# Attention on 64x64 tiles of the PE array, in six beats per key chunk, with the denominators summed in tiles and GpSimd doing part of the sums

**Profile.** How to read it: one execution, slowest core, us unless ns; L and a number is a source line. 1 busy time by engine, 2 the same in 40 slices (tenths; PEclk the granted TensorE clock), 3 DMA queues, 4 the chain that set the end, 5 groups by cost and what they waited for, 6 DMA issues and landing times.

```text
span 970.1 us, 32593 instructions; the slowest of 8 cores (964.7 to 970.1 us)
## 1 busy us (share of the span) xinstructions
PE 932.2 (96%) x12524; PEld 381.3 (39%) x12524; DVE 758.8 (78%) x1095; ACT 627.6 (65%) x739; POOL 27.4 (3%) x54
## 2 busy tenths in 40 slices
PE   2999999999999999999999999999999999999997
PEld 1443333333333333333333333333333333444443
DVE  3858879996788898889887887888888888742577
ACT  1666776775777777777777777777777776033322
POOL 0000000000000000000000000000000000100500
PEclk9999999999999999999999999999999999999999
DMA  8588797763111121120112110211110111542694
GB/s 199 163 226 256 237 293 208 232 223 104 35 31 38 34 57 46 45 44 27 45 46 45 47 46 24 48 43 46 35 46 24 46 46 46 157 126 67 196 314 164
DMA packets 30710, 100.71 MB, mean 104 GB/s; under 512 B 3680, under 2 KB 3680, under 8 KB 30304
## 3 DMA queue, kind: packets, MB, share of 16 engines
q1 hardware_dynamic: 20800, 75.56, 24.7%
q0 software_dynamic: 5152, 14.68, 7.1%
q10 hardware_dynamic: 4608, 8.39, 2.3%
HBM read 96.52 MB, written 8.39 MB: 108 GB/s over the span
## 4 chain that ended last, share of the span: by engine, by line
PE 90%; DVE 4%; DMA 2%; issue 2%; ACT 1%; DVEq 0%; SPq 0%; ACTq 0%
PE PS L342 41%; PE PS L338 15%; PE PS L472 13%; PE PS L456 13%; PE PS L371 3%; PE PS L490 2%; DMA arena<-xP 2%; PE PS L413 2%; PE PS L394 1%; ACT arena L560 1%; PE PS L404 1%; DVE arena L718 1%; DVE arena L683 0%; DVE arena L713 0%; DVE arena L707 0%
## 5 line engine op out<-in xcount | busy, mean ns | idle before, releaser
L560 ACT ACTIVATE arena<-PS 128x1024 bf16<-128x1024 f32 x512 | 496.2, 1022 | 198.8 <-PE PS L456 198.8
L342 PE MATMUL PS<-arena 128*32 128x512 bf16 x7552 | 450.2, 380 | 1.1 <-DVE arena L667 1.1
L342 PEld LDWEIGHTS PS<-arena 128*32 128x32 bf16 x7552 | 204.8, 97 | 204.0 <-issue 1.8
L456 PE MATMUL PS<-arena 64*128 64x512 bf16 x1024 | 155.7, 381 | 2.8 <-ACT arena L560 2.6
L472 PE MATMUL PS<-arena 128*32 128x512 bf16 x2048 | 157.6, 384 | 0.2 <-DVE arena L707 0.2
L338 PE MATMUL PS<-arena 128*128 128x512 bf16 x672 | 151.3, 379 | 0.0
L713 DVE TENSOR_TENSOR arena<-arena 128x1024 bf16<-128x1024 bf16 x200 | 136.1, 680 | 0.4 <-ACT arena L560 0.4
L702 DVE SCALAR_TENSOR_TENSOR arena<-arena 128x1024 bf16<-128x1024 f32 x64 | 82.2, 1284 | 34.4 <-PE PS L338 24.8
L338 PEld LDWEIGHTS PS<-arena 128*128 128x128 bf16 x672 | 65.6, 98 | 79.5 <-issue 0.7
L667 DVE TENSOR_SCALAR arena<-PS,arena 128x512 bf16<-128x512 f32 x96 | 71.5, 745 | 20.7 <-PE PS L342 19.9
L718 DVE TENSOR_TENSOR arena<-arena 128x1024 bf16<-128x1024 bf16 x100 | 69.0, 690 | 7.8
(11 more groups left out here) (51 smaller groups left out, 446.3 us busy)
## 6 DMA issues: line engine op xcount, KB each, us to landing
arena<-w1b SPq DMA_DIRECT2D x16, 1024.0 KB, 7.5
arena<-w1b SPq DMA_DIRECT2D x32, 512.0 KB, 3.8
arena<-w2b SPq DMA_DIRECT2D x16, 1024.0 KB, 7.3
arena<-w2b SPq DMA_DIRECT2D x32, 512.0 KB, 3.6
arena<-xP SPq DMA_DIRECT2D x16, 512.0 KB, 4.8
arena<-xT POOLq DMA_DIRECT2D x32, 256.0 KB, 9.4
outT<-arena ACTq DMA_DIRECT2D x32, 256.0 KB, 4.1
arena<-wvb POOLq DMA_DIRECT2D x2, 1024.0 KB, 15.4
```

Source lines behind the costliest of these rows:

```text
L342: mm = e.matmul(out[32 * q:32 * q + 32, :], stationary[:, c * 128 + 32 * q:c * 128 + 32 * q + 32], moving[c], start=(first and c == 0), st ...
L456: mm = e.matmul(bank(b + hh), kb[hp % 2][rows, kc * 128:(kc + 1) * 128], rhs, start=True, stop=True, tile_position=(64 * hh, 0))
L560: e.activation(out=pt[gi % PR][:], in_=PS[:, b:b + 1024], func=AF.Exp, scale=0.125, bias=-4.0).then_inc(a_exp, 1)
```

**Starting point.**

- time, median: 969.6 us
- profiled execution: its own time, and its span: 971.67 us, 970.1 us
- spans of the 8 cores: 964.7 to 970.1 us
- busy: PE, VectorE, ScalarE, GpSimd: 932.2, 758.8, 627.6, 27.4 us
- chain that ended last: PE 90%, VectorE 4%, transfers 2%, issue 2%, ScalarE 1%
- granted TensorE clock: 0.997 to 1.0 of 2.4 GHz
- exponential of one 128x1024 tile (512 of them): 1022 ns
- first and last matmul of the scores begin at: 69.3 and 816.9 us

**Reference program.**

```python
xn = (x - mean) / sqrt(var + 1e-5)                     # x: (8, 2048, 1024)
q, k, v = (xn @ Wq.T, xn @ Wk.T, xn @ Wv.T)            # split in 16 heads of 64
attn = softmax((q @ k.T) * 64 ** -0.5 * pmask)         # pmask: 1 or sigmoid(ipw), by the index modulo 64
s = attn @ v
Wq1 = clip(round(W1 / (mean(abs(W1)) + 1e-5)), -1, 1)  # Wq2 from W2 alike; W1 is 4096 x 1024
g = silu(relu(xn @ Wq1.T + b1) @ Wq2.T + b2)
out = x + s * g
```

**Modification.** All matmuls of the attention stage go to 64x64 tiles of the PE array: two column tiles in the upper 64 rows, two in the lower. Upper and lower rows each follow their own list of beats (a beat is one pair of 512-column matmuls in each half): S is a score matmul pair, c one chunk of a unit, P one P V, D one denominator matmul. The lower half runs the units nine chunks behind the upper, so that the halves write different banks at a time, and units now go round banks 5 to 7. A key chunk takes six beats (eight in two of the sixteen), 100 beats a step. The denominator is accumulated in bank 4, between one step's P V and the next one's, from sums over four key chunks each: in every step four such quad sums over a 128x2048 tile, and two additions that join the first three (`more_sum`). VectorE does them in 25 steps; in the first seven GpSimd does three of the four quad sums and both joins, each as four 128x512 additions. ScalarE takes the logarithm straight from bank 4, on 128 partitions. The unnormalised product goes from bank 4 into its final place and is scaled there. P has eight buffers in place of six. The sums of absolute weights are taken in halves.

```diff
-PR = 6
-TR = 6
-NRAW = 7
+PR = 8
+TR = 4
+NPOOL = 7
+LAG = 9
...
+BANK = [6 + i % 2 if i < NPRE else 5 + (i - NPRE) % 3 if i < NATT else (i - NATT) % 8
+        for i in range(len(UNITS))]
...
+def beats(t):
+    i, j = divmod(t, KC)
+    one, two, three = "Sccccc", "ScccPP", "SccPPP"
+    if (i == 0 and j < 2) or (i > 0 and j in (2, 5)):
+        return one, one
+    if i > 0 and j == 3:
+        return "Sccccccc", "SccDDDDc"
+    if i > 0 and j == 4:
+        return "SccDDDDc", "Sccccccc"
+    pv = three if i > 0 and 6 <= j <= 13 else two
+    return (one, pv) if j % 2 == 0 else (pv, one)
...
+def on_pool(m):
+    return m // 4 < NPOOL and m % 4 != 3
...
+        def quad_sum(m):
+            p = 4096 * (m % 2)
+            if m >= TR:
+                e.wait_ge(p_d, m // 4)
+            e.wait_ge(a_exp, 4 * m + 4)
+            for i in range(4):
+                e.tensor_tensor(out=tt[m % TR][:, 512 * i:512 * i + 512],
+                                in0=pt[:, p + 512 * i:p + 512 * i + 512],
+                                in1=pt[:, p + 2048 + 512 * i:p + 2048 + 512 * i + 512],
+                                op=ALU.add).then_inc(g_a, 1)
+        def more_sum(itp, n):
+            e.wait_ge(g_a, 4 * POOL_SUM[4 * itp + n])
+            if n == 2:
+                e.wait_ge(g_b, 8 * itp + 4)
+            for i in range(4):
+                cols = slice(512 * i, 512 * i + 512)
+                e.tensor_tensor(out=tt[0][:, cols], in0=tt[0][:, cols], in1=tt[n][:, cols],
+                                op=ALU.add).then_inc(g_b, 1)
...
+        for itp in range(NITP):
+            if itp < NPOOL:
+                quad_sum(4 * itp)
+                quad_sum(4 * itp + 1)
+                more_sum(itp, 1)
+                quad_sum(4 * itp + 2)
+                more_sum(itp, 2)
...
+        def half(u, c, row):
+            out = bank(BANK[U_OF[u]])
+            rows = slice(row, row + 64)
+            if u[0] == "THR":
+                if row == 64 and c == 0:
+                    e.wait_ge(v_gs, u[1] + 1)
+                    e.matmul(out[:, 0:1], onesf[:], gsum[u[1]][:], start=True, stop=True).then_inc(p_u, 1)
+                return
+            if row == 64 and c == 0:
+                e.wait_ge(p_uu, UPPER_AT[u])
+            for q in range(2):
+                if u[0] == "V":
+                    col = c * T + u[1] * 128 + 64 * q
+                    stationary, moving = xn[rows, col:col + 64], wv[1][rows, c * 512:(c + 1) * 512]
+                else:
+                    w, m = operands(u)
+                    stationary, moving = w[rows, c * 128 + 64 * q:c * 128 + 64 * q + 64], m[c][rows]
+                mm = e.matmul(out[64 * q:64 * q + 64, :], stationary, moving, start=(row == 0 and c == 0),
+                              stop=(row == 64 and c == 7), tile_position=(row, 64 * q))
+            if row == 64 and c == 7:
                 mm.then_inc(p_u, 1)
+            if row == 0 and c == 7:
+                mm.then_inc(p_uu, 1)
...
+        def scores(k, hh):
...
+            out = bank(2 * (k % 2) + hh)
+            for q in range(2):
+                col = kc * 128 + 64 * q
+                mm = e.matmul(out[64 * q:64 * q + 64, :], kb[hp % 2][rows, col:col + 64], rhs,
+                              start=True, stop=True, tile_position=(64 * hh, 64 * q))
+            if hh == 1:
...
+        def pv(k, row):
...
+            first = k in BATCH
+            if row == 64:
+                if kc == 0 and itp >= 1:
+                    e.wait_ge(a_ln, itp)
+                if k == HP // 2 * TS * KC:
+                    wait_out_of_psum(e, [("V", tc) for tc in range(KC)])
+                e.wait_ge(a_exp, k + 1)
+            if first and row == 64 and kc > 0:
+                e.wait_ge(p_pv, k)
+            if first and row == 0:
+                e.wait_ge(p_pl, k + BATCH[k])
+            rows = slice(row, row + 64)
+            for q in range(2):
+                col = 128 * (hp * KC + kc) + 64 * q
+                p = 1024 * (k % PR) + 512 * q
+                mm = e.matmul(bank(4)[64 * q:64 * q + 64, :], vt[rows, col:col + 64], pt[rows, p:p + 512],
+                              start=(row == 64 and kc == 0), stop=(row == 0 and kc == KC - 1),
+                              tile_position=(row, 64 * q))
+            mm.then_inc(p_pv if row == 0 else p_pl, 1)
+        def den(itp, d, row):
+            if row == 64 and d == 0:
+                e.wait_ge(v_n, itp + 1)
+                if itp >= NPOOL:
+                    e.wait_ge(v_b, 2 * (itp - NPOOL + 1))
+                else:
+                    e.wait_ge(g_b, 8 * (itp + 1))
+                wait_quad_sum(e, 4 * itp + 3)
+            if row == 0 and d == 0:
+                e.wait_ge(p_dl, itp + 1)
+            rows = slice(row, row + 64)
+            for q in range(2):
+                col = 1024 * (d % 2) + 512 * q
+                mm = e.matmul(bank(4)[64 * q:64 * q + 64, :], ones64[rows, :], tt[3 * (d // 2)][rows, col:col + 512],
+                              start=(row == 64 and d == 0), stop=(row == 0 and d == 3), tile_position=(row, 64 * q))
+            if d == 3:
+                mm.then_inc(p_d if row == 0 else p_dl, 1)
...
+        for t in range(NHP):
+            du, dl = 0, 0
+            for up, lo in zip(*beats(t)):
+                if up == "S":
+                    scores(t, 0)
+                elif up == "P":
+                    pv(pu, 0)
+                    pu += 1
+                elif up == "D":
+                    den(t // KC - 1, du, 0)
+                    du += 1
+                else:
+                    upper_chunk(cu)
+                    cu += 1
+                if lo == "S":
...
+        def exps(k):
+            b = 1024 * (k % 2)
+            e.wait_ge(p_s, k + 1)
+            if k >= PR:
+                e.wait_ge(p_pv, k - PR + 1)
+                wait_quad_sum(e, (k - PR) // 4)
+            e.activation(out=pt[:, 1024 * (k % PR):1024 * (k % PR + 1)], in_=PS[:, b:b + 1024], func=AF.Exp,
                          scale=0.125, bias=-4.0).then_inc(a_exp, 1)
...
+            e.wait_ge(p_d, itp + 1)
+            e.activation(out=lnd[:], in_=bank(4), func=AF.Ln).then_inc(a_ln, 1)
+
+        def recip(itp):
             e.wait_ge(a_ln, itp + 1)
             if itp >= 1:
                 e.wait_ge(v_s, itp)
+            e.activation(out=rcp[:], in_=lnd[:], func=AF.Exp, scale=-1.0).then_inc(a_rc, 1)
...
-            e.tensor_reduce(out=gred[:, i:i + 1], in_=gam[i % GR][:], axis=AX.X, op=ALU.add,
-                            apply_absolute_value=True).then_inc(v_gam, 1)
+            for r in range(2):
+                e.tensor_reduce(out=gred[:, 2 * i + r:2 * i + r + 1], in_=gam[i % GR][:, 1024 * r:1024 * (r + 1)],
+                                axis=AX.X, op=ALU.add, apply_absolute_value=True).then_inc(v_gam, 1)
...
-            e.tensor_copy(out=un[itp % 2][:], in_=bank(4)).then_inc(v_n, 1)
+            e.tensor_copy(out=s_of[hp][:, qs * 512:(qs + 1) * 512], in_=bank(4)).then_inc(v_n, 1)
...
+        def quad_sum(m):
+            p = 4096 * (m % 2)
+            if m >= TR:
+                e.wait_ge(p_d, m // 4)
+            e.wait_ge(a_exp, 4 * m + 4)
+            e.tensor_tensor(out=tt[m % TR][:], in0=pt[:, p:p + 2048], in1=pt[:, p + 2048:p + 4096],
+                            op=ALU.add).then_inc(v_a, 1)
...
+        def more_sum(itp, n):
+            wait_quad_sum(e, 4 * itp + n)
+            if n == 2:
+                e.wait_ge(v_b, 2 * (itp - NPOOL) + 1)
+            e.tensor_tensor(out=tt[0][:], in0=tt[0][:], in1=tt[n][:], op=ALU.add).then_inc(v_b, 1)
...
+            if j == 2 and itp >= 1:
+                numerators(itp - 1)
+            if t % 4 == 0 and t >= 4 and not on_pool(t // 4 - 1):
+                quad_sum(t // 4 - 1)
+            if j == 10 and itp >= NPOOL:
+                more_sum(itp, 1)
+            if j == 14 and itp >= NPOOL:
+                more_sum(itp, 2)
+            if j == 9 and itp >= 1:
+                attended(itp - 1)
```

More of the change, by code:

```diff
@@ L77 @@
 LASTF2 = [("F2", NQ - 1, dc, ts) for dc in range(DC) for ts in range(TS)]
-BANK = [6 + i % 2 if i < NATT else (i - NATT) % 8 for i in range(len(UNITS))]
+BANK = [6 + i % 2 if i < NPRE else 5 + (i - NPRE) % 3 if i < NATT else (i - NATT) % 8
+        for i in range(len(UNITS))]
 ON_ACT = {u for u in TAIL if u[0] == "F1"} | set(LASTF2)
+def beats(t):
[9 more added lines that the diff above has]
+    return (one, pv) if j % 2 == 0 else (pv, one)
+DONE_IN = {}
+_c = -LAG
+for _t in range(NITP * KC):
+    for _b in beats(_t)[1]:
+        if _b == "c":
+            if 0 <= _c < 8 * NGR and _c % 8 == 7 and SLOT[_c // 8] is not None:
+                DONE_IN.setdefault(_t, []).append(SLOT[_c // 8])
+            _c += 1
+LOWER_LEFT = range(_c, 8 * NGR)
+DONE_AFTER = [SLOT[c // 8] for c in LOWER_LEFT if c % 8 == 7 and SLOT[c // 8] is not None]
+DONE_HP = {u: t for t in DONE_IN for u in DONE_IN[t]}
+BATCH = {}
+_k = 0
+for _t in range(NITP * KC):
+    _p = beats(_t)[1].count("P")
```

(192 more changed lines are left out.)

191 lines of the change are left out of this document (66 added, 125 removed).

**Estimate beforehand.** TensorE was taken to bound the attention stage. One tile shape cuts that stage from 745 to 685 us, about 910 us for the kernel; 14 us for GpSimd's additions and 5 for VectorE and bank 4 make 929 us, between 907 and 958.

**Outcome.** New time over old: 1.042, so slower.

The kernel takes 1007.88 us in the median against 969.33 before: a ratio of 1.042 with a 95% interval of 1.038 to 1.046. It is slower, by 38.6 us. The chip has a slower state, which one execution of each kernel fell into; the ratio is over the others alone, and so is not the quotient of the two medians. The profiled execution took 1004.61 us, and its slowest core's span is 1003.1 us.

What follows compares the result with a forecast made beforehand.

Steps and rivals of the forecast that it cites:

- Each change between 64x128 and 128x32 tiles costs about 0.12 us, 62 us over 256 groups: TensorE's attention matmuls before the change: each switch of tile shape costs about 0.12 us, 0.24 a group, 62 us in all.
- with one shape a stage of 685 us: Attention stage after the change: 32 steps of 100 beats at 0.214 us make 685 us, against 745 computed for before.
- the 910 that the prediction had for the tiles alone: Whole kernel with the tile switching gone and nothing lost elsewhere: about 910 us.
- GpSimd may need 2.5 times as much as VectorE: I add 2 us a step, 14 in all: First seven steps: GpSimd's 20 additions a step must stay below about 1 us each; 14 us added in all.
- VectorE's own sums move no less than before; some 0.2 us a step, 5 us: VectorE's sums, and P V, denominator and next P V sharing bank 4: some 0.2 us a step, 5 us added.
- It stays over 80% busy and serves everything in order: VectorE after the change: over 80% busy, serving its queue in order; part of the reason for the 5 us added.
- The rival named, a GpSimd addition of 2 us and 1040 us: First seven steps: additions of 2 us make steps of some 40 us, kernel about 1040; any slower result had chance 0.07.

**Why the prediction was wrong.**

The main cause: the change saves some 60 us of TensorE's time, as forecast, but the attention stage takes 91 us longer than its beats (779.9 us for 689), where the prediction had added 19, and the sums that replace the old denominators are two thirds of it: with them cut down on both engines the stage took 719.5 us. GpSimd's additions in the first seven steps are the largest part. With each of them cut to 64 of 512 columns, and every wait kept, the kernel took 972.65 us in place of 1007.88, 35 us less and nearly all of the 38.6 us by which the change is slower. VectorE's sums in the later 25 steps are the second: with them alone cut to 64 of 2048 columns the kernel took 979.44 us, 28 less, and with both cut down the kernel took 944.81 us, 63 less than the changed kernel and 2.7% faster than before.

The forecast was 79 us short (929 for 1007.88). Some 42 us of that lie in the first eight steps (56 over the beats, where 14 had been added), 30 in the later ones (35 for 5), 4 in the beats (689 for 685) and the rest outside the stage.

- **"Each change between 64x128 and 128x32 tiles costs about 0.12 us, 62 us over 256 groups", and with one shape a stage of 685 us: right.** A beat takes 0.215 us in the trace. Where VectorE's sums were cut down the later steps took 21.8 us in the mean, against 23.2 before and 21.5 for 100 beats. The kernel with both engines' sums cut down has a stage of 719.5 us, 30 above the 689 of the beats; less those 30 its 944.81 would be some 915, near the 910 that the prediction had for the tiles alone. The section Key Properties of the Trainium skill's page TensorEngine Tiling (Array Packing) says that a change of the tiling mode drains TensorE; the trace agrees, with 0.12 us for each change before, and nothing lost between scores, P V and units of one shape after.
- **"GpSimd may need 2.5 times as much as VectorE: I add 2 us a step, 14 in all": the step that failed first.** The price was not far off: 1.157 us in the median, 1.28 in the mean, where the sum had 1.07. But a limit was treated as a slope: by the prediction's own price twenty additions take 21.4 us, a whole step, and it added 2. At 1.28 us they are 25.6 us of work in a step of 21.5 us, and 23 at the 1.15 us of an addition that VectorE does not disturb, so GpSimd paces the step, and it does not even get to work all the time: ScalarE waits for the third quad sum, GpSimd for ScalarE's next exponentials and for the denominators to be read. A step of the first seven took 28.5 us, 7 over the beats, and with GpSimd's additions cut down 25.2. Taking the third quad sum ahead of the first join, to shorten the one wait, made the other longer and the kernel 14 us slower (1021.91). The section Elementwise — side-by-side cycle accounting of the Trainium skill's page GPSIMD Engine Reference has 4497 ns for an fp32 addition of 2048 columns, an estimate of 1.12 us for 512; the trace agrees for bf16 (1.14 at the least, 1.157 in the median).
- **"VectorE's own sums move no less than before; some 0.2 us a step, 5 us": mis-sized, it was 28 us.** That is what the kernel gained with these sums cut down; the later steps' excess fell from 1.4 to 0.3 us a step. VectorE is less busy after than before (709 against 759 us). What the prediction counted was its busy time; what matters is how long a unit's bank may wait. What VectorE had in front of a late eviction was a sum of 1.2 us and then a quantisation of 0.75 and 1.28 us. A unit's lower half runs nine chunks behind the upper, so a bank is in use for about 17 of the 24 chunks of its turn, and with some 1.5 beats per chunk there are about 2.3 us left to empty it. The sum, the quantisation and the eviction miss that; with the sums cut down, the quantisation and the eviction nearly always met it (1.7 us of waits in place of 13.0). Before, with a unit done at once, there were about 3.8 us (a group of 2.82 us and the scores and P V of the next). That the sums in the queue make the lateness is shown; that the narrower slack is what lets it show is argued from the order of the beats, not tried.
- **"It stays over 80% busy and serves everything in order", with no price for the first seven steps: a missed term.** It was busy 78% of the first seven steps and 75% of the later ones, and the share told nothing of the waits. The absolute sums, 74.5 us of VectorE's time, all lie in these steps. Cutting them to 64 of 1024 columns, when the other sums were already short, gave 9 us more (935.82). In that kernel the first seven steps still have 17 us over their beats, 14.4 of them waits for which the profile names no releaser; no term had those, and their cause stays open.
- **The rival named, a GpSimd addition of 2 us and 1040 us:** the right mechanism and the wrong size. Singly, additions did take up to 2.16 us, beside an addition, a product or a quantisation on VectorE.
- **The tail was not in the sum.** It takes 155.5 us from the last exponential to the end, before 150.9, and 153.6 to 154.2 in the six kernels with sums moved or cut down. There are 8 more whole matmuls in it, and the lower half's last chunks; it was not tried apart.

**What to carry to other kernels.**

Making one tile shape of mixed matmuls is worth its switches, here 0.12 us each, but a faster TensorE leaves the other engines less time in each step: work out for each of them not its busy share but the longest stretch of its queue that a buffer has to wait for (here a sum and a quantisation, 3.3 us), and set it against the buffer's free time (some 2.3 us by the order of the beats). An engine that must finish more work per step than the step lasts sets the step, and with dependences both ways it sets more than that. Before giving a slow engine a share, cost its whole chain in one step, and cut its operations down in a test run to see what the rest would take.

**What the runs showed of the hardware.**

**VectorE and GpSimd slow each other down.** Groups of VectorE by line, first from 67 to 267 us, beside GpSimd's additions, then from 340 to 800 us, without them (busy us, mean ns, idle before); the lines are the same operations (L814 an absolute sum, L846 a quad sum, L860 the product that scales the result):

```profile
L814 DVE TENSOR_REDUCE arena<-arena 128x1 f32<-128x1024 f32 x64 | 74.5, 1206 | 0.0
...
L846 DVE TENSOR_TENSOR arena<-arena 128x2048 bf16<-128x2048 bf16 x7 | 12.7, 1812 | 0.0
...
L860 DVE TENSOR_TENSOR arena<-arena 128x512 bf16<-128x512 bf16 x6 | 5.5, 913 | 0.0
```

```profile
L846 DVE TENSOR_TENSOR arena<-arena 128x2048 bf16<-128x2048 bf16 x81 | 98.8, 1220 | 37.1 <-PE PS L593 18.9 <-ACT arena L693 17.9
...
L860 DVE TENSOR_TENSOR arena<-arena 128x512 bf16<-128x512 bf16 x20 | 8.3, 417 | 0.0
```

The addition goes from 1.22 to 1.81 us and the product from 0.42 to 0.91; the reduction, with one input, took 1.206 us beside GpSimd and 1.208 where GpSimd's additions were cut to 64 columns. In that kernel, in the same steps and beside the same transfers of the weights, the addition took 1.21 us and the product 0.41, so the transfers are not the reason. GpSimd's additions lie between 1.14 and 2.16 us: of its 140, the 96 that ran beside none of VectorE's additions, products and quantisations took 1.14 to 1.17 us, and all 25 above 1.3 us ran beside one. The section Who interferes with whom of the Trainium skill's page SBUF — State Buffer says that a VectorE instruction with two SBUF inputs contends with a GpSimd instruction that reads SBUF, and that a reduction never does; the trace agrees, with these numbers for the additions, the products and the reductions.

**TensorE can wait with no releaser in the profile.** In the kernel with all sums cut down, TensorE's timeline (L554 is the scores) and the transfers from 117 to 123 us:

```profile
118.48 0.41 PE L554 MATMUL PS<-arena 64*64 64x512 bf16 x3
121.39 0.40 PE L554 MATMUL PS<-arena 64*64 64x512 bf16 x1 [2.50 <-issue]
```

```profile
q1 hardware_dynamic: 400, 1.54, 93.9%
q8 instruction: 1, 0.02, 0.9%
```

Between two of the four matmuls of one score beat TensorE stops for 2.5 us, though the profile shows nothing that it waits for. One instruction transfer of 16,384 bytes lies in this stretch; by the trace it starts at 119.0 us, 2.4 us before TensorE goes on. The other nine such waits in steps 1 to 7 of this run also end 2.2 to 3.8 us after the start of one; such a transfer starts every 7 us or so. They lie in the stretch where the weights' transfers fill the queues (a DMA share of 0.73); in the later steps, at 0.16, there is none over 0.25 us. So TensorE seems to wait for its own instructions; that the weights' transfers hold them up was not tried and stays open. The section Instruction fetch mechanics of the Trainium skill's page Runtime: NRT & Kernel Launch says that instructions come in 16 KiB blocks and that crossing into the next is mostly hidden; the size agrees with the trace, while here 14.4 us in seven steps were not hidden, if these waits are what they seem.
